# Perceiver layer on eight cores: the FFN bias as a column added in gelu, four gelus, a spectral product in halves, and TensorE's dummies tied to search steps

## The chip, the cores and the metric

One Trainium2 chip, eight cores, one program on all of them; each core has its own two of the sixteen sequences. The metric is the device time in microseconds of the slowest core; each figure for the kernel before is from one run, and the median of three stands for it. The profile is one execution, read with its own time.

## What is computed

A layer of three parts: cross attention with a top-32 choice and a long convolution (S4D) by Fourier transform, a small self attention, and a mixture of eight experts. What the change touches is the first part:

```python
attn = top-k(32) softmax over 512 context rows, mean over 4 heads
c_t  = attn @ V
x  = layernorm(x_text) ; x = x * (1 + gate * scale_in) + gate * shift_in     # FiLM from c_t
y  = irfft(rfft(x) * rfft(K)) + x * D_skip                                   # S4D
y  = y * (1 + gate * scale_out) + gate * shift_out
xt = x_text + y
h  = layernorm(xt, g_ffn, b_ffn)
h  = gelu(h @ W1 + b1) @ W2 + b2
xt = layernorm(xt + h, g_norm_out, b_norm_out)
```

## The kernel before, in words

Per core there are 64 tokens (2 sequences of 32) and 2 x 512 context rows. Nothing is looped over HBM: 17 loads are issued at the start (the experts' weights last) and all work is written out by hand, engine by engine, with semaphores; the order of the lines of an engine's block is its order of execution.

TensorE (`pe`, from L717) has little to do until the experts. Between its products it runs dummies, `keep_warm(n)` (L722): bf16 products of a constant 128 x 128 tile with itself. `pulse(name, value, n)` (L727) waits for a semaphore and then runs n of them, so that they are spread over another engine's work. The ones of `search_step` follow VectorE's search (`largest`, `strike`, L494 to L515: sixteen steps of finding the eight largest and striking them out, for the two sequences in turn).

The stretch of the first change: after the products for `winc` (L786) and `wvf` (L787), `bias_hidden(half)` (L766) puts the FFN's bias into the two banks `ps_hid`, ahead of the product that is later accumulated onto it (L855): for each of the four blocks k of 128 hidden units one product of `w1` with `b_ffn` as a broadcast column, one product of a row of `b1` with a row of ones (one active row), and five dummies. Then `xg` (L795), four dummies, and the products of attention for sequence 0 and 1 (L803), each with dummies behind it, and the context products (L812), `uT` (ScalarE), FiLM (L818, L819).

VectorE multiplies the search's result (`prob`, L528), makes most terms of the S4D kernel (L543), then `xf` (L555), `spec` (L566: both halves, real and imaginary, in one operation on 256 columns), `yf` and `xt` (L570, L572), the layer norm's statistics. ScalarE (from L972) does the exponentials (L1042), copies from PSUM by the helper `copy` (L976), `headsel` (L1052), sums of terms (L1059), then `shift0`, `xt0` (L1076, L1078), a load of gelu's table, and gelu on each half (L1084). GpSimd (from L1132) does other terms, `xtF` (L1209) and `w2c` (L1212), and the powers of the norms.

An f32 product shows in the trace as two matmul instructions (passes).

Of the kernel before, what the change touches and what calls it, by code (L numbers as in the profile page):

```python
# [18 lines left out]
ALU = mybir.AluOpType  # L19
# [88 lines left out]
SMALL, NSMALL = pack({"s4": 4 * NS, "log_dt": 1, "powers": NP_, "D_skip": 1, "mod_gate": 1, "g_in": 1, "g_ffn": 1, "b_ffn": 1,  # L108
# [5 lines left out]
ROW0, NROW0 = pack({"b1": HID, "bq": D, "bk": D, "bv": D})  # L114
# [39 lines left out]
def perceiver_layer(nc, ap):  # L154
    with ExitStack() as ctx:
# [17 lines left out]
        ps_hid = [ps_att, ps_y]  # L173
# [3 lines left out]
        ps_tokens = ps_score[0]  # L177
        ps_base = ps_film
# [40 lines left out]
        def col(name):  # L219
            return small[:, SMALL[name]]  # L220
# [4 lines left out]
        def first_row(name):  # L225
# [9 lines left out]
        diag_in = sb("diag_in", [D, D])  # L235

# [138 lines left out]
            "in_wg in_wu in_wd ones_set mask_ready tmask_ready "  # L375
            "xcT_ready xcT_sb q_ready qbd_ready qk_ready qk_sb score_ready "
            "rep_ready scale_ready negmax_ready rden_ready search_step den_ready exp_ready prob_ready selmask_ready headsel_ready attn_ready attnT_sb u_ready uT_sb "
            "var_in_ready rs_in_ready negmean_ready shift0_ready xt0_ready diag_in_ready xg_ready xnb_ready xb_ready film_in_ready film_out_ready film_sb xtF_ready "
# [7 lines left out]
            "s4_dt s4_dta s4_turn s4_kfr s4_rounded s4_kround s4_kang s4_mag s4_fold s4_cs s4_squares s4_abs s4_inv s4_G s4_Gb s4_Z s4_P s4_base s4_terms s4_sums s4_first s4_skip s4_K s4_KT s4_KT_sb s4_KF XF_sb "  # L386
            "w2sum_ready w2mean_ready w2c_ready wvf_ready wvf_sb winc_ready winc_sb won_sb "
            "dve_step pool_step"
# [34 lines left out]
        def _(dve):  # L423
# [136 lines left out]
            v.tensor_reduce(w2sum[:], w2, AX_X, ALU.add).then_inc(s["w2sum_ready"], 1)  # L560
            dve.wait_ge(s["w2sum_ready"], 1)
            v.tensor_scalar(w2mean[:], w2sum[:], 1.0 / D, None, ALU.mult).then_inc(s["w2mean_ready"], 1)

            dve.wait_ge(s["s4_KF"], 1)
            dve.wait_ge(s["XF_sb"], 1)
            v.tensor_tensor(spec[:], ps_fin[:, 2 * D:].rearrange("p (i d) -> p i d", i=2), XF[:].unsqueeze(1).broadcast_to([P, 2, D]), ALU.mult).then_inc(s["specprod_ready"], 1)  # L566
# [150 lines left out]
        def _(pe):  # L717
# [148 lines left out]

            mm(ps_w[:, 0:TOK], first_row("bq"), ones[:, 0:TOK], start=True, stop=False)
# [105 lines left out]
        def _(act):  # L973
# [5 lines left out]

            loads = list(range(TABLE_LOADS))  # L980
# [35 lines left out]
            a(kround[:, high, :], kfr[:, high, :], ACT.Copy, bias=ROUNDER).then_inc(s["s4_rounded"], 1)  # L1016
            act.wait_ge(s["s4_rounded"], 1)
# [14 lines left out]
            a(tmask[:], tmask_u8[:], ACT.Copy, scale=1.0 / H).then_inc(s["tmask_ready"], 1)  # L1032
            act.wait_ge(s["tmask_ready"], 1)
# [273 lines left out]
```

## Time and profile before

| | |
|---|---|
| three runs | 70.30, 70.39, 70.55 us |
| the profiled execution | 70.38 us; span of its slowest core 68.5 us |
| spans of the cores | 61.5 to 68.5 us |
| busy, core 2 | PE 63.5, VectorE 42.5, ScalarE 34.2, GpSimd 25.1 us |
| TensorE's granted clock, core 2, 40 slices | `9999999999965555555558999999999999999996` |

The page is that of core 2, the slowest. The last row has one digit for each fortieth of the span, in tenths of 2.4 GHz. PE's busy time counts dummies too, so 93% busy says nothing of its load; what is to be read is which wait ends last, and at what clock each stretch ran.

### The profile page before, as it was taken

The page shows a single profiled execution, that of the slowest core. Times are in us where ns is not written, and L with a number is a line of the kernel's source. Part 1 is how long each engine was busy: PE and PEld are TensorE (multiplying, and loading weights), DVE is VectorE, ACT ScalarE, POOL GpSimd, SP SyncE. Part 2 cuts the span into 40 slices and gives each one's busy share as a digit, 9 for nine tenths or more (in the row PEclk, how much of TensorE's full clock was granted, in tenths as well). Part 3 has the DMA queues.
Part 4 walks back from the last instruction along what each step waited for, and adds up shares of the span by engine and source line. Part 5 has one row for each costly group of instructions (what it writes and reads, how often), then busy time and mean ns, then how long its engine had stood idle before and what let it go on. Part 6 is the DMA issues. An engine that isn't in the chain of part 4 may idle for free.

```text
span 68.5 us, 1445 instructions; the slowest of 8 cores (61.5 to 68.5 us)
## 1 busy us (share of the span) xinstructions
PE 63.5 (93%) x504; PEld 46.8 (68%) x504; DVE 42.5 (62%) x175; ACT 34.2 (50%) x113; POOL 25.1 (37%) x39
## 2 busy tenths in 40 slices
PE   5999999989999999999999999999999999988920
PEld 5999569667878999945867887777333372776510
DVE  4347689999999980025216768156749937983330
ACT  0816999999995406332940181122444358354200
POOL 1005985999999930000353203500200003034230
PEclk9999999999965555555558999999999999999996
DMA  0967598999999899999940000000000000000000
GB/s 0 187 153 214 29 225 257 254 327 332 326 373 335 301 349 344 335 344 335 373 191 0 0 0 0 10 0 0 0 0 0 0 0 0 0 5 10 0 0 19
DMA packets 2207, 9.64 MB, mean 141 GB/s; under 512 B 404, under 2 KB 1045, under 8 KB 1816
## 3 DMA queue, kind: packets, MB, share of 16 engines
q1 hardware_dynamic: 1976, 9.38, 44.0%
q10 hardware_dynamic: 224, 0.17, 2.0%
q8 instruction: 4, 0.07, 0.4%
q14 instruction: 3, 0.02, 0.1%
HBM read 9.52 MB, written 0.03 MB: 139 GB/s over the span
## 4 chain that ended last, share of the span: by engine, by line
PE 70%; DVE 13%; DMA 6%; issue 3%; ACT 2%; POOL 1%; ACTq 1%; DVEq 0%
PE ps_film L725 9%; DMA small<-in_small 6%; PE ps_score L916 6%; PE ps_q L725 5%; PE ps_score L803 5%; DVE R L501 4%; PE ps L725 4%; PE ps_q L812 4%; PE ps_score L764 3%; PE ps_y L933 3%; DVE top L497 3%; PE ps_film L916 3%; PE ps_score L831 2%; PE ps L863 2%; PE ps_w L839 2%
## 5 line engine op out<-in xcount | busy, mean ns | idle before, releaser
L725 PE MATMUL ps_film<-const-bfloat16-1.0 128*128 128x128 bf16 x184 | 16.8, 250 | 1.1 <-PEq L1300 0.8
L725 PEld LDWEIGHTS ps_film<-const-bfloat16-1.0 128*128 128x128 bf16 x184 | 13.8, 115 | 3.8 <-issue 2.2
L985 ACT ACT_TABLE_LOAD x5 | 6.4, 1283 | 2.0 <-issue 1.9
L1144 POOL TENSOR_TENSOR rsz<-msz,halfneg 128x1 f32<-128x1 f32 x4 | 2.2, 557 | 11.8 <-ACT junk L1111 11.8
L916 PE MATMUL ps_score<-wg,hT 128*64 128x512 f32 x16 | 4.3, 618 | 0.1
L725 PE MATMUL ps_q<-const-bfloat16-1.0 128*128 128x128 bf16 x36 | 4.4, 274 | 0.0
L653 DVE SCALAR_TENSOR_TENSOR sg<-th,ps_score 128x512 f32<-128x512 f32 x4 | 2.8, 688 | 2.4 <-ACT th L1101 2.3
L501 DVE MATCH_REPLACE8 R<-top,R 128x512 f32<-128x512 f32 x6 | 4.0, 675 | 0.0
L1101 ACT ACTIVATE th<-ps_score,rhalf 128x512 f32<-128x512 f32 x4 | 2.7, 682 | 2.4 <-PE ps_score L916 1.4
L543 DVE SCALAR_TENSOR_TENSOR terms<-Z,ps_film 128x128 f32<-128x128 f32 x18 | 3.9, 278 | 0.0
L1144 POOL TENSOR_TENSOR rs<-vare,halfneg 64x1 f32<-64x1 f32 x3 | 1.6, 546 | 6.0 <-DVE squared L590 4.1
L497 DVE MAX8 top<-R 128x8 f32<-128x512 f32 x6 | 3.8, 679 | 0.0
L1209 POOL TENSOR_TENSOR xtF<-xt,film_out 64x128 f32<-64x128 f32 x1 | 0.4, 446 | 9.2 <-ACT xt L1078 9.2
L803 PE MATMUL ps_score<-headsel,prob 128*128 128x32 f32 x16 | 3.7, 397 | 0.0
L803 PEld LDWEIGHTS ps_score<-headsel,prob 128*128 128x128 f32 x16 | 3.7, 334 | 0.0
L725 PEld LDWEIGHTS ps_q<-const-bfloat16-1.0 128*128 128x128 bf16 x36 | 3.2, 132 | 0.6 <-issue 0.3
L1203 POOL TENSOR_TENSOR terms<-Z,Pb 128x512 f32<-128x512 f32 (+1 forms) x4 | 3.4, 861 | 0.2
L555 DVE TENSOR_TENSOR xf<-xnb,ps_score 64x128 f32<-64x128 f32 x1 | 0.3, 278 | 5.0 <-PE ps_score L818 5.0
L1169 POOL TENSOR_TENSOR Z<-cs,mag 128x512 f32<-128x512 f32 (+1 forms) x3 | 3.3, 1088 | 0.3 <-ACT cs L1012 0.3
L1059 ACT ACTIVATE terms<-terms 128x128 f32<-128x128 f32 x10 | 3.0, 298 | 0.7 <-POOL terms L1203 0.7
L725 PE MATMUL ps<-const-bfloat16-1.0 128*128 128x128 bf16 x31 | 2.9, 246 | 0.0
L812 PE MATMUL ps_q<-attnT,ctxG 128*96 128x32 f32 x16 | 2.7, 345 | 0.0
(275 smaller groups left out, 140.9 us busy)
## 6 DMA issues: line engine op xcount, KB each, us to landing
wg<-in_wg SPq DMA_DIRECT2D x1, 2048.0 KB, 16.2
wu<-in_wu SPq DMA_DIRECT2D x1, 2048.0 KB, 21.3
wd<-in_wd SPq DMA_DIRECT2D x1, 2048.0 KB, 26.1
wpack<-in_wpack SPq DMA_DIRECT2D x1, 816.0 KB, 8.6
rows<-in_rows SPq DMA_DIRECT2D x1, 516.0 KB, 10.6
ctxT<-in_ctxT SPq DMA_DIRECT2D x2, 192.0 KB, 4.6
ctxG<-in_ctxG SPq DMA_DIRECT2D x1, 384.0 KB, 8.8
wlater<-in_wlater SPq DMA_DIRECT2D x1, 324.0 KB, 9.8
```

What stands on the lines that cost most here:

```text
L497: v.max(top[:, b, r * LANES:(r + 1) * LANES], src).then_inc(s["search_step"], 1)
L501: v.match_replace(R[:, b, :], top[:, b, r * LANES:(r + 1) * LANES], src, TAKEN).then_inc(s["search_step"], 1)
L543: last = v.scalar_tensor_tensor(terms[:, tap, :], Z[:, slot(i)].rearrange("p c n -> p (c n)"), 1.0, ps_base[:, b * 2 * NS:(b + 1) * 2 * NS ...
L725: mm(idle[:, 0:P], unit, unit, start=True, stop=True)
L803: last = mm(ps_score[b][:, c * T:(c + 1) * T], prob[:, b, c * P:(c + 1) * P], headsel[:, b, :], start=True, stop=True)
L812: last = mm(ps_q[0:DV, P + b * T:P + (b + 1) * T], ctxG[:, b, c, :], attnT[:, b, c, :], start=(c == 0), stop=(c == GC - 1))
L916: last = mm(ps[j % 2][i * TOK:(i + 1) * TOK, :], hT[:, 0, :], w[:, 2 * j + i, :], start=True, stop=True)
L985: a(nothing[:, n:n + 1], ones[:, 0:1], func)
L1059: a(terms[:, tap, :], terms[:, tap, :], ACT.Copy, accum_out=K[:, tap:tap + 1]).then_inc(s["s4_sums"], 1)
L1144: g.tensor_tensor(dst, src, halfneg[0:dst.shape[0], 0:dst.shape[1]], ALU.pow).then_inc(s[done], 1)
L1169: return g.tensor_tensor(Z[:, part.start + 1:part.stop + 1], cs[:, part], mag[:, part, :].unsqueeze(2).broadcast_to([P, k, 2, NS]), ALU.mult)
L1203: g.tensor_tensor(terms[:, i * BASE + part[0]:i * BASE + part[1], :], z, Pb[:, part[0]:part[1]].rearrange("p b c n -> p b (c n)"), ALU.mul ...
```

## The change

The bias of the hidden layer, `W1^T b_ffn + b1`, is made as a column per partition (128 x 4) in a corner of `ps_w`, copied to `bias` by ScalarE, and added by gelu's own bias operand. The hidden products then start their banks themselves, one bank for each of four blocks, with one gelu each. The dummies that stood within the bias block go to the search steps 11 to 16, and there are more. The spectral product is made in two operations, with the kernel's two transforms in two banks. `shift0` is computed earlier, and some semaphores are merged into counters (`act_step`, `dve_step`). `b1` moves from the load `row0` to `small`.

```diff
-        ps_hid = [ps_att, ps_y]
+        ps_hid = [ps_att, ps_y, ps_score[1], ps_w]
+        ps_freq = [ps_fin, ps_y]
...
 VectorE
-            v.tensor_reduce(w2sum[:], w2, AX_X, ALU.add).then_inc(s["w2sum_ready"], 1)
-            dve.wait_ge(s["w2sum_ready"], 1)
+            step(v.tensor_reduce(w2sum[:], w2, AX_X, ALU.add))
...
-            dve.wait_ge(s["s4_KF"], 1)
             dve.wait_ge(s["XF_sb"], 1)
-            v.tensor_tensor(spec[:], ps_fin[:, 2 * D:].rearrange("p (i d) -> p i d", i=2), XF[:].unsqueeze(1).broadcast_to([P, 2, D]), ALU.mult).then_inc(s["specprod_ready"], 1)
+            for i in range(2):
+                dve.wait_ge(s["s4_KF"], i + 1)
+                v.tensor_tensor(spec[:, i, :], ps_freq[i][:, 2 * D:3 * D], XF[:], ALU.mult).then_inc(s["specprod_ready"], 1)
...
 TensorE
-            def bias_hidden(half):
-
-                for c in range(HC // 2):
-                    k = half * HC // 2 + c
-                    mm(hidden(k), w1[:, k * P:(k + 1) * P], col("b_ffn").broadcast_to([P, TOK]), start=(c == 0), stop=False)
-                    mm(hidden(k), first_row("b1")[:, k * P:(k + 1) * P], ones[:, 0:TOK], start=False, stop=False)
-                    keep_warm(PULSE - 1, ps_q[:, 3 * P:])
...
+            column = ps_w[:, 3 * D:3 * D + HC]
+            pe.wait_ge(s["in_const"], 16)
+            mm(column, ident, col("b1"), start=True, stop=False)
+            for k in range(HC):
+                last = mm(column[:, k:k + 1], w1[:, k * P:(k + 1) * P], col("b_ffn"), start=False, stop=(k == HC - 1))
+            last.then_inc(s["bias_ready"], 1)
             spare = ps_q[:, 3 * P:]
             pe.wait_ge(s["scale_ready"], 2)
-            pe.wait_ge(s["in_row0"], 16)
-            for half in range(2):
-                bias_hidden(half)
+            keep_warm(PULSE, spare)
+            for i in range(11, 15):
+                pulse("search_step", i, PULSE, spare)
             pe.wait_ge(s["diag_in_ready"], 1)
             pe.wait_ge(s["winc_sb"], 1)
+            pe.wait_ge(s["bias_sb"], 1)
             mm(ps_w[0:TOK, 0:D], xcT[:], diag_in[:], start=True, stop=True).then_inc(s["xg_ready"], 1)
             keep_warm(4, spare)
+            pulse("search_step", 15, PULSE + 1, spare)
+            pulse("prob_ready", 1, PULSE, spare)
...
-                keep_warm(8 if b == 0 else 4, spare)
+                keep_warm(10 if b == 0 else 6, spare)
...
             for i in range(2):
-                last = mm(ps_fin[:, (2 + i) * D:(3 + i) * D], taps[:, i, :], KT[:], start=True, stop=True)
-            last.then_inc(s["s4_KF"], 1)
+                mm(ps_freq[i][:, 2 * D:3 * D], taps[:, i, :], KT[:], start=True, stop=True).then_inc(s["s4_KF"], 1)
...
-            pe.wait_ge(s["specprod_ready"], 1)
             for i in range(2):
+                pe.wait_ge(s["specprod_ready"], i + 1)
                 last = mm(ps_w[0:TOK, D:2 * D], inverse[:, i, :], spec[:, i, :], start=(i == 0), stop=(i == 1))
...
             for k in range(HC):
-                last = mm(hidden(k), w1[:, k * P:(k + 1) * P], xhT[:], start=False, stop=(k % (HC // 2) == HC // 2 - 1))
-                if k % (HC // 2) == HC // 2 - 1:
-                    last.then_inc(s["up_ready"], 1)
+                mm(ps_hid[k][:, 0:TOK], w1[:, k * P:(k + 1) * P], xhT[:], start=True, stop=True).then_inc(s["up_ready"], 1)
...
             for k in range(HC):
-                if k % (HC // 2) == 0:
-                    pe.wait_ge(s["gelu_ready"], k // (HC // 2) + 1)
+                pe.wait_ge(s["gelu_ready"], k + 1)
                 last = mm(ps_set[0:TOK, 0:D], hg[:, k, :], w2c[:, k, :], start=(k == 0), stop=(k == HC - 1))
             last.then_inc(s["down_ready"], 1)
+            pe.wait_ge(s["in_row0"], 16)
...
 ScalarE
+            copy(bias[:], ps_w[:, 3 * D:3 * D + HC], "bias_ready", "bias_sb")
             copy(winc[:], ps_w[:, 2 * D:3 * D], "winc_ready", "winc_sb")
...
+            act.wait_ge(s["rs_in_ready"], 1)
+            act.wait_ge(s["negmean_ready"], 1)
+            shifted = mark(a(shift0[:], negmean[:], ACT.Copy, scale=rs_in[:, 0:1]))
             sum_terms(0, range(2))
...
-            act.wait_ge(s["rs_in_ready"], 1)
-            act.wait_ge(s["negmean_ready"], 1)
-            a(shift0[:], negmean[:], ACT.Copy, scale=rs_in[:, 0:1]).then_inc(s["shift0_ready"], 1)
-            act.wait_ge(s["shift0_ready"], 1)
+            need(shifted)
             a(xt0[:], x[:], ACT.Identity, bias=shift0[:], scale=rs_in[:, 0:1]).then_inc(s["xt0_ready"], 1)
             load_table(ACT.Gelu)
-            for i in range(2):
-                act.wait_ge(s["up_ready"], i + 1)
-                part = slice(i * HC // 2, (i + 1) * HC // 2)
-                a(hg[:, part].rearrange("p k t -> p (k t)"), ps_hid[i][:, 0:HC // 2 * TOK], ACT.Gelu).then_inc(s["gelu_ready"], 1)
+            for k in range(HC):
+                act.wait_ge(s["up_ready"], k + 1)
+                a(hg[:, k, :], ps_hid[k][:, 0:TOK], ACT.Gelu, bias=bias[:, k:k + 1]).then_inc(s["gelu_ready"], 1)
```

## Rows read from the trace of the kernel before

**Rows 1.** List of cores: span, mean granted TensorE clock.

```profile
core 1: 62.1 us, clock 0.999
core 2: 68.5 us, clock 0.866
...
core 6: 68.4 us, clock 0.867
```

**Rows 2.** Windows, core 2: stretch, its length, busy us of each engine (instructions), clock, DMA.

```profile
16.00:19.00 3.00, 3.00 (x30) 2.59 (x28) 2.89 (x8) 2.99 (x8) 2.92 (x4) 1.00 1.05 347
19.00:20.00 1.00, 1.00 (x10) 0.84 (x8) 1.00 (x4) 1.00 (x6) 1.00 (x1) 0.73 0.97 344
20.00:24.00 4.00, 4.00 (x27) 3.50 (x24) 3.96 (x28) 2.15 (x12) 3.84 (x6) 0.50 0.99 322
...
36.00:38.00 2.00, 2.00 (x22) 1.61 (x20) 1.36 (x6) 0.00 (x0) 0.91 (x2) 0.87 0.00 0
```

**Rows 3.** Windows, core 1.

```profile
20.00:24.00 4.00, 4.00 (x49) 3.72 (x46) 3.96 (x26) 2.88 (x18) 3.84 (x6) 1.00 1.02 330
```

**Rows 4.** Timeline of TensorE, core 2: start us, duration us, then the instructions.

```profile
15.96 0.33 PE L770 MATMUL ps_att<-small,wpack 128*128 128x64 f32 x2
16.22 0.43 PE L771 MATMUL ps_att<-ones,row 1*128 1x64 f32 x2
16.58 0.46 PE L725 MATMUL ps_q<-const-bfloat16-1.0 128*128 128x128 bf16 x5
...
21.19 1.86 PE L803 MATMUL ps_score<-headsel,prob 128*128 128x32 f32 x8
22.87 1.04 PE L725 MATMUL ps_q<-const-bfloat16-1.0 128*128 128x128 bf16 x8
```

**Rows 5.** Timeline, core 1, attention to `xf`.

```profile
20.78 1.03 PE L803 MATMUL ps_score<-headsel,prob 128*128 128x32 f32 x8
...
21.64 0.63 PE L725 MATMUL ps_q<-const-bfloat16-1.0 128*128 128x128 bf16 x8
...
23.21 1.49 PE L812 MATMUL ps_q<-attnT,ctxG 128*96 128x32 f32 x16
...
25.78 0.28 DVE L555 TENSOR_TENSOR xf<-xnb,ps_score 64x128 f32<-64x128 f32 x1
```

**Rows 6.** Timeline of ScalarE, core 1.

```profile
12.14 0.15 ACT L1020 ACTIVATE negscale_x<-ps_q 128x2 f32<-128x2 f32 x1
...
18.04 0.25 ACT L978 ACTIVATE winc<-ps_w 128x128 f32<-128x128 f32 x1
...
21.44 0.31 ACT L1059 ACTIVATE terms<-terms 128x128 f32<-128x128 f32 x1 [0.48 <-POOL terms L1203]
```

**Rows 7.** Timeline, core 1, from the taps to `xt`.

```profile
27.39 0.29 ACT L1076 ACTIVATE shift<-negmean,rs_in 64x1 f32<-64x1 f32 x1
...
27.49 0.76 PE L725 MATMUL ps_film<-const-bfloat16-1.0 128*128 128x128 bf16 x10
27.59 0.42 DVE L566 TENSOR_TENSOR spec<-ps_score,XF 128x256 f32<-128x256 f32 x1 [0.41 <-PE ps_score L831]
...
28.17 0.65 PE L839 MATMUL ps_w<-spec,const 128*64 128x128 f32 x4
...
28.70 1.03 POOL L1212 TENSOR_TENSOR w2c<-wlater,w2mean 128x512 f32<-128x512 f32 x1
...
29.18 0.70 DVE L572 TENSOR_TENSOR xt<-yf,xtF 64x128 f32<-64x128 f32 x1
```

**Rows 8.** Timeline, core 2, `xt`.

```profile
36.02 0.28 DVE L572 TENSOR_TENSOR xt<-yf,xtF 64x128 f32<-64x128 f32 x1
```

**Rows 9.** Timeline, core 1, the FFN.

```profile
32.02 0.66 PE L855 MATMUL ps_att<-xhT,wpack 128*128 128x64 f32 x4
...
32.72 0.28 ACT L1084 ACTIVATE hg<-ps_att 128x128 f32<-128x128 f32 x1 [3.00 <-PE ps_att L855]
...
33.14 1.06 PE L863 MATMUL ps<-w2c,hg 128*64 128x128 f32 x8
```

More of the change, by code:

```diff
@@ L107 @@
 FIRST, NFIRST = pack({"wq": D, "wkT": DV, "headmask": H})
-SMALL, NSMALL = pack({"s4": 4 * NS, "log_dt": 1, "powers": NP_, "D_skip": 1, "mod_gate": 1, "g_in": 1, "g_ffn": 1, "b_ffn": 1,
+SMALL, NSMALL = pack({"s4": 4 * NS, "log_dt": 1, "powers": NP_, "D_skip": 1, "mod_gate": 1, "b1": HC, "g_in": 1, "g_ffn": 1, "b_ffn": 1,
                       "in_norm": 1, "out_norm": 1})
@@ L113 @@
 LATER, NLATER = pack({"wout": D, "w2": HC * D, "wrT": E})
-ROW0, NROW0 = pack({"b1": HID, "bq": D, "bk": D, "bv": D})
+ROW0, NROW0 = pack({"bq": D, "bk": D, "bv": D})
 ROWS, NROWS = pack({"b2": D, "b_in": D, "g_out": D, "b_out": D, "eb": E, "enorm": PAIRS * D})
@@ L235, in perceiver_layer @@
         diag_in = sb("diag_in", [D, D])
+        bias = sb("bias", [P, HC])
         ones = sb("ones", [1, P])
@@ L374, in perceiver_layer @@
             "in_query in_first in_x in_small in_ctx0 in_ctx1 in_mask in_tmask in_token in_const in_w in_wlater in_ctxg in_rows in_row0 in_bfilm "
-            "in_wg in_wu in_wd ones_set mask_ready tmask_ready "
+            "in_wg in_wu in_wd ones_set mask_ready "
             "xcT_ready xcT_sb q_ready qbd_ready qk_ready qk_sb score_ready "
             "rep_ready scale_ready negmax_ready rden_ready search_step den_ready exp_ready prob_ready selmask_ready headsel_ready attn_ready attnT_sb u_ready uT_sb "
-            "var_in_ready rs_in_ready negmean_ready shift0_ready xt0_ready diag_in_ready xg_ready xnb_ready xb_ready film_in_ready film_out_ready film_sb xtF_ready "
+            "var_in_ready rs_in_ready negmean_ready xt0_ready diag_in_ready xg_ready xnb_ready xb_ready film_in_ready film_out_ready film_sb xtF_ready "
             "xf_ready spec_ready specprod_ready conv_ready xt_var xt_rs xt_ready xt_dev_ready xtT_ready xtT_sb xt_factor xhT_ready up_ready gelu_ready "
@@ L385, in perceiver_layer @@
             "acc_ready accT_ready accT_sb mso_ready rso_ready out_ready x3_ready stored "
-            "s4_dt s4_dta s4_turn s4_kfr s4_rounded s4_kround s4_kang s4_mag s4_fold s4_cs s4_squares s4_abs s4_inv s4_G s4_Gb s4_Z s4_P s4_base s4_terms s4_sums s4_first s4_skip s4_K s4_KT s4_KT_sb s4_KF XF_sb "
-            "w2sum_ready w2mean_ready w2c_ready wvf_ready wvf_sb winc_ready winc_sb won_sb "
-            "dve_step pool_step"
+            "s4_dt s4_dta s4_turn s4_kfr s4_kround s4_kang s4_mag s4_cs s4_squares s4_abs s4_inv s4_G s4_Gb s4_Z s4_P s4_base s4_terms s4_sums s4_first s4_skip s4_K s4_KT s4_KT_sb s4_KF XF_sb "
+            "w2mean_ready w2c_ready wvf_ready wvf_sb winc_ready winc_sb bias_ready bias_sb won_sb "
+            "act_step dve_step pool_step"
         ).split()
@@ L740, in factor_rows @@
                 mm(ps_q[:, 0:TOK], rs[:, i:i + 1].broadcast_to([TOK, P]), ident_tok, start=True, stop=True).then_inc(s[done], 1)
-            def hidden(k):
-                half, c = divmod(k, HC // 2)
-                return ps_hid[half][:, c * TOK:(c + 1) * TOK]
             keep_warm(WARM["start"])
@@ L978, in copy, with mark, need @@
                 a(dst, src, ACT.Copy, **kw).then_inc(s[done], 1)
+            steps = [0]
+            def mark(ins):
+                steps[0] += 1
+                ins.then_inc(s["act_step"], 1)
+                return steps[0]
+            def need(value):
+                act.wait_ge(s["act_step"], value)
             loads = list(range(TABLE_LOADS))
@@ L1008, in turned_angles @@
                 act.wait_ge(s["s4_kang"], n + 1)
-                a(fold[:, part, :], kang[:, part, :], ACT.Abs).then_inc(s["s4_fold"], 1)
+                folded = mark(a(fold[:, part, :], kang[:, part, :], ACT.Abs))
                 a(cs[:, part, 1, :], kang[:, part, :], ACT.Sin, scale=2 * SIN_MAX)
-                act.wait_ge(s["s4_fold"], n + 1)
+                need(folded)
                 a(cs[:, part, 0, :], fold[:, part, :], ACT.Sin, bias=quarter[:], scale=-2 * SIN_MAX).then_inc(s["s4_cs"], 1)
@@ L1015, in _ @@
             act.wait_ge(s["s4_kfr"], 1)
-            a(kround[:, high, :], kfr[:, high, :], ACT.Copy, bias=ROUNDER).then_inc(s["s4_rounded"], 1)
-            act.wait_ge(s["s4_rounded"], 1)
+            need(mark(a(kround[:, high, :], kfr[:, high, :], ACT.Copy, bias=ROUNDER)))
             a(kround[:, high, :], kround[:, high, :], ACT.Copy, bias=-ROUNDER).then_inc(s["s4_kround"], 1)
@@ L1031, in _ @@
             act.wait_ge(s["in_tmask"], 16)
-            a(tmask[:], tmask_u8[:], ACT.Copy, scale=1.0 / H).then_inc(s["tmask_ready"], 1)
-            act.wait_ge(s["tmask_ready"], 1)
+            need(mark(a(tmask[:], tmask_u8[:], ACT.Copy, scale=1.0 / H)))
             for b in range(BC):
@@ L1245, in layouts @@
         "s4": s4, "log_dt": column(f["xattn_log_dt"]), "powers": k["powers"], "D_skip": column(f["xattn_D_skip"]),
-        "mod_gate": column(f["xattn_mod_gate"]), "g_in": column(f["xattn_g_norm_in"]), "g_ffn": column(f["xattn_g_ffn"]), "b_ffn": column(f["xattn_b_ffn"]),
+        "mod_gate": column(f["xattn_mod_gate"]), "b1": f["xattn_b1"].reshape(HC, P).T, "g_in": column(f["xattn_g_norm_in"]), "g_ffn": column(f["xattn_g_ffn"]), "b_ffn": column(f["xattn_b_ffn"]),
         "in_norm": column(f["ffn_in_norm_w"]), "out_norm": column(f["ffn_out_norm_w"]),
@@ L1262, in layouts @@
         "wlater": packed(LATER, weights),
-        "row0": packed(ROW0, {"b1": f["xattn_b1"][None], "bq": f["attn_bq"][None],
+        "row0": packed(ROW0, {"bq": f["attn_bq"][None],
                               "bk": f["attn_bk"][None], "bv": f["attn_bv"][None]}),
```

## Prediction

> **What bounds the kernel now.** I read the list of cores first [rows 1]. The time is that of the slowest core, and the eight are not alike: six take 61.5 to 62.1 us, cores 2 and 6 take 68.5 and 68.4, and these two alone have a mean granted clock near 0.87. So the 70.38 us of this execution (the three runs: 70.3 to 70.55) are set by what two cores lose and six don't.
>
> Next the stretches of core 2 [rows 2]. The granted clock is 1.00 until 19 us, 0.73 in 19 to 20, so it fell from 2.4 to 1.2 GHz near 19.5 (half of it gone for 0.54 of that us), stays at 0.50, and is 0.87 in 36 to 38, so it rose near 36.5. In 20 to 24 us TensorE begins 27 matmuls where core 1 at full clock begins 49 [rows 3]. The loss is 68.5 - 62.1 = 6.4 us over 17 us of low clock, 0.38 us per low us.
>
> What did TensorE do before the fall? Its timeline [rows 4]: from 15.96 to about 20 us it ran `bias_hidden`, four times the group of an f32 product of `w1` with a broadcast column (two passes of 64 columns), an f32 product with one active row (two passes again) and five bf16 dummies. TensorE shows as busy for 3.00 of 3.00 us there [rows 2], so it was not idleness that preceded the fall but work of this kind: in each group of 0.98 us, 0.4 us are dummies, the rest short f32 passes. On core 1 the same group ran 0.25 us later and the clock stayed; no row shows why the one core falls and the other doesn't, so this stretch is near the edge on all of them.
>
> Then, on a core with full clock, what path sets the end, since the change must be priced there too. On core 1: search on VectorE, the attention products, `xf` at 25.78 [rows 5], taps, `spec`, inverse transform, `xt`, layer norm, FFN [rows 7, 9], attention, experts.
>
> **The change part by part.**
>
> *Bias block out, column in.* Out go 16 f32 passes and 20 dummies (16.2 to 20.2 us on core 1). In come 10 f32 passes over 4 or 1 columns: their price is a load of 128 x 128 f32 weights each. The nearest row is the eight such passes with 32 columns in 1.03 us [rows 5], 0.12 each with the last one's tail off: 1.15 us; the other end is half of the 0.33 to 0.43 us that the old pairs took [rows 4], 0.2 each, 2 us. I take 1.15. Then come 6 + 4 x 6 = 30 dummies. One more dummy at full clock costs 0.06 us ((0.76 of ten [rows 7] - 0.63 of eight [rows 5]) / 2 = 0.065), so 1.8 us. Their waits are for steps 11 to 14; the search steps cost VectorE about 0.65 us, and step 14 falls near 18.4, before the last group is due. So the product `xg` is reached near 16.2 + 1.15 + 1.8 = 19.2 on core 1, instead of 20.17. It now also waits for `bias_sb`: behind it on TensorE stand `xg` and both attention products. The copy of 128 x 4 is like the 0.15 us copy of 128 x 2 [rows 6], stands behind the two exponentials and ahead of `winc` (18.04), and is done by 18.25: no stall, about 0.9 us to spare. `winc`, `wvf` and the first `headsel` move by 0.15 us, which the waits of their readers cover.
>
> *Does the clock stay?* Between `wvf` and `xg` TensorE now runs one quiet 1.15 us and 1.8 us of unbroken full-size dummies, and 17 more between `xg` and the first attention product (4, 7 and 6; before 4). In the old stretch from 15.96 to the fall at 19.5 core 2 had 15 dummies with 14 or 15 short f32 passes; in the same 3.5 us it now has 34. That is the reason why I expect no fall on cores 2 and 6, and it is worth 6.4 us. Later on nothing is taken from TensorE, so a core that kept its clock from 20 us on should keep it still.
> The Trainium skill speaks against this step ("TensorE: Matmul & The Clock Gate", "Why this matters for your kernels"): a drop in mid-kernel is avoided by leaving TensorE no idle gap between bursts. By that rule the fall here would have had nothing to end, as no gap stood before it; the trace differs from the rule, 3.00 us busy of 3.00 and then a fall, and a result by the rule is a rival below.
>
> *More dummies around attention.* 13 after `xg`, 2 after each attention product. On core 1: `xg` done 19.5, 17 dummies 1.0, so the first attention product at 20.55 to 20.65 rather than 20.78 (its `headsel` comes at 20.45). Then +4 x 0.06 = +0.24: the context product (23.21, [rows 5]) moves by +0.1, and with it `uT` and `xf`. Ends: 0, since VectorE's terms end at 25.65 anyway, and +0.9, if the ten passes cost 2 us. I take +0.1.
>
> *`shift0` moved ahead.* 0.29 us of ScalarE [rows 7] leave the stretch after `film_out` and go between `headsel` and the first sum of terms, where ScalarE idles 0.48 us for GpSimd [rows 6]: hidden; without that cover it costs 0.29 on the sums. `xt0` then starts 0.3 earlier, and so do `xtF` and `w2c` on GpSimd. That matters: on core 1 `xt` took 0.70 us (29.18 to 29.88) beside `w2c` (28.70 to 29.73) [rows 7]; on core 2, with `w2c` over, the same operation took 0.28 [rows 8]. With `w2c` ending at 29.42 instead of 29.73, `xt` ends at 29.57: -0.31. If `xt` is only slowed while both run (0.42 more for 0.55 of overlap), the overlap left is 0.24 and the gain 0.24; the far end is 0. I take -0.3.
> The Trainium skill ("SBUF — State Buffer", "SBUF: two separate sides") states that VectorE with two SBUF inputs and GpSimd lock one shared port pair against each other for a whole instruction; by it the gain is the 0.31, by mere slowing 0.24. The trace agrees with the lock: `xt` ended 0.15 us after `w2c` did.
>
> *Spectral product in halves.* `spec` (0.42 us, over at 28.01) is followed by the inverse product at 28.17 [rows 7]. Between the taps and that product TensorE has ten dummies, from 27.49, 0.06 each: they end at 28.1 by themselves. So the earlier first half is hidden behind dummies: 0 to -0.15, taken -0.05. If the dummies weren't there it would be some 0.3.
>
> *Four gelus.* Before, four passes (from 32.02), gelu at 32.72, the down product at 33.14 [rows 9]. Now the first two passes suffice: gelu near 32.44, over by 32.75 (a half-width one costs at most the old 0.28, plus what its per-partition bias costs; 0.31 taken). TensorE's eight passes run to 32.97, so the down product starts there, -0.17. Its four pairs come every 0.26 us; the gelus come every 0.25 or so, paced by the passes: no stall. If each needed its full 0.31 in turn, the last would be ready at 33.7 and still in time for the fourth pair (33.75). Ends -0.2 and +0.2; taken -0.15.
>
> *The rest* is priced at nothing: semaphores merged on VectorE and ScalarE, the wait for `row0` (landed long before), and 2 KB more in the load of `small`, which core 2 waits for (137 KB in 4.35 us: at most +0.1).
>
> **Sum**, with core 1 as the slowest core once none falls: 62.1 + 0.1 - 0.3 - 0.05 - 0.15 = 61.7 us of span. Around the span lie 70.38 - 68.5 = 1.9 us. Forecast 63.6 us. Its own range: all gains at their far ends 63.3, all losses 65.1, but these don't come together; with the spread of the slowest core's start some 63.0 to 64.4.
>
> **The rivals.**
> *Late fall.* The clock is kept at 19.5 and lost further on: cores 2 and 6 pass the sparse stretch of the layer norms and the FFN at full clock for the first time, 6 us earlier than now. For it: nobody has seen these two there. Against: six cores pass it at 1.00. The experts' 512-column products soon follow, so a fall would last 3 to 7 us; at 0.38 us per us that is 1.3 to 2.6, in the middle 63.6 + 1.9 = 65.5 us.
> *The fall has another cause*, so the change doesn't do what its first part would: two cores still fall near 19.5. They have then passed `xg`, so the 13 new dummies run at half clock: a dummy costs 0.05 more there (1.04 against 0.63 for eight [rows 4, 5]), 0.11. Core 2: `xg` 18.9, four dummies to 19.45, 13 x 0.11 = 1.4, first attention product at 20.85 instead of 21.19; +4 x 0.11 after: +0.1. With `xt` free of `w2c` there already and the gelus' -0.15: 70.3 us, no change. The skill's idle-gap rule would lead here.
> *Slower: the fall moves ahead.* The ten passes with 1 to 4 columns are the quietest stretch TensorE has had. If the clock falls right behind them (core 2: 17.1) and returns at the same place of the program, 2.4 us more are low: +0.9 us, 63.6 + 6.4 + 0.9 = 70.9 us. It decides if these 1.15 us weigh more than the dummies on both sides of them; against it, dummies and the 512-column product for `wvf` stand right before and 30 dummies right after.
>
> **How the numbers follow.** Forecast 0.77 (the fall follows this stretch on both cores and nowhere else), late fall 0.09, another cause 0.08, fall ahead 0.06. The range leaves out the last two and takes in the late fall with the ends of the terms: 63.0 to 66.3. Faster by over 0.3% (about what a measurement of this kernel can tell from no change): forecast, late fall and a little of the third, 0.88; within 0.3%: 0.05; slower: 0.07.
>
> **What would show it.** Right: all eight cores at a clock of 0.98 or more and within 1 us of each other; `xg` near 19.2; `xt` near 0.4 us long; four gelus 0.25 us apart, the first before 32.2; the inverse product starting right after its dummies. Wrong: a core with 0.50 in any stretch from 6 to 56 us. The forecast falls with the first part alone; all the others together are worth 0.4 us.

## The result, and the profile after

| | before | after |
|---|---|---|
| executions beside one another | 70.30, 70.34, 70.39, 70.55 us | 63.79, 63.83, 63.99, 65.03 us |
| median | 70.37 us | 63.91 us |
| profiled execution: time, slowest span | 70.38, 68.5 us | 65.03, 63.2 us |
| spans of the cores in it | 61.5 to 68.5 us | 60.8 to 63.2 us |

A fifth execution of the kernel after took 64.32 us. The ratio of the two, taken over executions that nothing else disturbed, is 0.9095 (0.9043 to 0.9148). All four executions of the kernel before have a time that, in the further ones below, goes only with a core that lost its clock. The forecast was 63.6, the range 63.0 to 66.3. The profiled execution is the slowest of the four, for a reason that is seen below.

The list of cores of the kernel after (span, mean granted clock) answers to [rows 1]:

```profile
core 1: 60.8 us, clock 0.979
core 2: 62.0 us, clock 1.000
...
core 6: 61.2 us, clock 0.979
core 7: 63.2 us, clock 0.979
```

The four cores left out read 0.986 to 0.996. No core has lost its clock in mid-kernel; core 2, with 68.5 us before, takes 62.0. Core 7 is the slowest, and not by a fall. The windows of core 2 after (columns as in [rows 2]) cover the stretches where it fell before:

```profile
16.00:19.00 3.00, 3.00 (x39) 2.76 (x38) 3.00 (x9) 2.99 (x7) 2.92 (x3) 1.00 1.00 355
19.00:20.00 1.00, 1.00 (x15) 0.72 (x13) 0.89 (x3) 1.00 (x6) 1.00 (x2) 1.00 0.98 328
20.00:24.00 4.00, 4.00 (x54) 3.89 (x51) 3.96 (x27) 3.38 (x17) 3.84 (x5) 1.00 0.99 334
```

39 matmuls begin in 16 to 19 us, where there were 30 [rows 2], and 54 in 20 to 24 where there were 27 on the fallen core and 49 on one at full clock [rows 3]. The timeline of core 2 after, from the column to `xt` and the FFN, answers to [rows 4 to 9]:

```profile
16.42 0.28 PE L779 MATMUL ps_w<-small,const 128*128 128x4 f32 x2
16.56 1.03 PE L781 MATMUL ps_w<-small,wpack 128*128 128x1 f32 x8
17.45 1.92 PE L727 MATMUL ps_q<-const-bfloat16-1.0 128*128 128x128 bf16 x30
18.35 0.15 ACT L973 ACTIVATE bias<-ps_w 128x4 f32<-128x4 f32 x1
19.30 0.43 PE L791 MATMUL ps_w<-diag_in,xcT 128*64 128x128 f32 x2
19.67 1.17 PE L727 MATMUL ps_q<-const-bfloat16-1.0 128*128 128x128 bf16 x17
20.80 1.05 PE L801 MATMUL ps_score<-headsel,prob 128*128 128x32 f32 x8
21.23 0.29 ACT L1068 ACTIVATE shift<-negmean,rs_in 64x1 f32<-64x1 f32 x1
...
26.07 0.28 DVE L557 TENSOR_TENSOR xf<-xnb,ps_score 64x128 f32<-64x128 f32 x1 [0.21 <-PE ps_score L816]
...
27.77 0.76 PE L727 MATMUL ps_film<-const-bfloat16-1.0 128*128 128x128 bf16 x10
...
28.46 0.65 PE L836 MATMUL ps_w<-spec,const 128*64 128x128 f32 x4
28.65 1.03 POOL L1216 TENSOR_TENSOR w2c<-wlater,w2mean 128x512 f32<-128x512 f32 x1
29.14 0.28 DVE L572 TENSOR_TENSOR yf<-ps_w,film_out 64x128 f32<-64x128 f32 x1 [0.94 <-PE ps_w L836]
29.46 0.37 DVE L574 TENSOR_TENSOR xt<-yf,xtF 64x128 f32<-64x128 f32 x1
...
31.98 0.43 PE L852 MATMUL ps_att<-xhT,wpack 128*128 128x64 f32 x2
...
32.45 0.31 ACT L1088 ACTIVATE hg<-ps_att,bias 128x64 f32<-128x64 f32 x1 [2.78 <-PE ps_att L852]
32.68 0.31 ACT L1088 ACTIVATE hg<-ps_y,bias 128x64 f32<-128x64 f32 x1
...
32.90 0.31 ACT L1088 ACTIVATE hg<-ps_score,bias 128x64 f32<-128x64 f32 x1
...
33.02 1.09 PE L857 MATMUL ps<-w2c,hg 128*64 128x128 f32 x8
```

The column's ten passes take 1.03 us (16.42 to 17.45), the thirty dummies 1.85, `xg` starts at 19.30. `xt` takes 0.37 us. The gelus come 0.22 us apart. The 30 dummies ran in 1.92 us and the 17 in 1.17, without a pause between them: each search step and the first `prob` that they wait for had been there by then, on all eight cores. So the waits of the dummies didn't spread them here; their number alone filled the time.

Core 7's 63.2 us come from its first ten microseconds. Its timeline of TensorE:

```profile
5.67 0.66 PE L752 MATMUL ps_q<-xcT,first 128*128 128x64 f32 x2 [0.80 <-DMA first<-in_first]
6.12 1.49 PE L727 MATMUL ps_film<-const-bfloat16-1.0 128*128 128x128 bf16 x12
```

and the same on core 2:

```profile
4.39 0.39 PE L752 MATMUL ps_q<-xcT,first 128*128 128x64 f32 x2
4.61 0.87 PE L727 MATMUL ps_film<-const-bfloat16-1.0 128*128 128x128 bf16 x12
```

The load `first` was 1.28 us later, and twelve dummies took 1.49 us in place of 0.87, near the price of half clock (eight in 1.04, [rows 4]). The windows give core 7 a granted clock of 1.00 here too, so only these durations show it. This lateness, not a fall, set the profiled time.

### The profile page after: what moved, and what is told of

The parts are those of the page before. It is cut to its first block, busy times and chain, and to the rows that moved or that the text cites. A ratio compares the mean times of both kernels' runs of the same rounds, so it can differ in the third digit from the quotient of the medians.

```text
span 63.2 us, 1490 instructions; the slowest of 8 cores (60.8 to 63.2 us)
## 1 busy us (share of the span) xinstructions
PE 57.5 (91%) x525; PEld 42.1 (67%) x525; DVE 42.8 (68%) x176; ACT 34.9 (55%) x116; POOL 24.9 (39%) x39
## 4 chain that ended last, share of the span: by engine, by line
PE 70%; DVE 12%; DMA 7%; issue 3%; ACT 2%; POOL 1%; SPq 1%; DVEq 0%
PE ps_film L727 12%; DMA first<-in_first 7%; PE ps_score L911 7%; PE ps_q L727 6%; DVE R L503 4%; PE ps L727 4%; PE ps_y L928 3%; DVE top L499 3%; PE ps_score L761 3%; PE ps_score L801 3%; PE ps_film L911 3%; PE ps_q L810 2%; PE ps L857 2%; PE ps_q L755 1%; PE ps_w L781 1%
## 5 line engine op out<-in xcount | busy, mean ns | idle before, releaser
L727 PEld LDWEIGHTS ps_q<-const-bfloat16-1.0 128*128 128x128 bf16 x63 | 4.0, 103 | 0.2 <-issue 0.2
L1153 POOL TENSOR_TENSOR ca<-small 128x256 f32<-128x256 f32 x1 | 0.7, 723 | 5.8 <-DMA small<-in_small 5.8
L1148 POOL TENSOR_TENSOR rhalf<-qms,halfneg 128x1 f32<-128x1 f32 x1 | 0.6, 567 | 5.4 <-DVE qms L646 5.4
L928 PEld LDWEIGHTS ps_y<-wd,prT 128*64 128x64 f32 x32 | 1.8, 137 | 1.0 <-issue 1.0
L928 PE MATMUL ps_y<-wd,prT 128*64 128x128 f32 x32 | 2.1, 275 | 0.2 <-DVE zw L666 0.2
L928 PE MATMUL ps_w<-wd,prT 128*64 128x128 f32 x32 | 2.2, 276 | 0.0
```

What stands on the lines that cost most here:

```text
L727: mm(idle[:, 0:P], unit, unit, start=True, stop=True)
L928: last = mm(ps_z[j % 2][i * TOK:(i + 1) * TOK, 0:D], prT[:, j % 2, c, i * TOK:(i + 1) * TOK], wd[:, 2 * j + i, c, :], start=(c == 0), stop ...
L1148: g.tensor_tensor(dst, src, halfneg[0:dst.shape[0], 0:dst.shape[1]], ALU.pow).then_inc(s[done], 1)
```

## The experiments

The kernels below were timed on four chips (e2 to e5 on one, e6 to e10, e11 to e13, e14), each beside the kernel before, and the kernel after was not run again beside them. This gave 37 further executions of the kernel before. **They changed the picture of the kernel before**: in 24 of the 37 one to three cores had a clock below 0.9 (43 cores in all, cores 0 to 7 each at least once), and the time was 70.1 to 72.8 us; in 13 none had, and the time was 64.0 to 66.0 us (64.04, 64.13, 64.24, 64.37 the lowest, median 65.18). So each core falls now and then, and not cores 2 and 6 always. That the fallen cores lost their clock at the bias block in these executions too is inferred: their mean clock is 0.865 to 0.872, as that of cores 2 and 6 in the one that was profiled.

Since the slowest of eight cores is a coarse measure, I also give for each kernel the median span of all cores whose mean clock is 0.97 or more, over all executions. For the kernel before it is 62.0 us (61.8, 61.9, 61.9, 62.1 on the four chips), for the kernel after 61.55 (all 40 cores of its five executions). As the kernel before differs by up to 0.3 us between chips, so small a difference between kernels on different chips shows nothing by itself; distances within a trace, such as from `xf` to the end of `xt`, agree within 0.02 us on all cores at full clock. Times outside the span are 1.8 us.

**Only the density of the bias block (e2).** The kernel before with ten dummies in each of its four bias groups:

```diff
-                    keep_warm(PULSE - 1, ps_q[:, 3 * P:])
+                    keep_warm(2 * (PULSE - 1), ps_q[:, 3 * P:])
```

> The kernel before with ten dummies in place of five in each of the four groups of the bias block; everything else is as before. My theory is that the clock of some cores falls because TensorE does too little dense work in that block: with 20 more dummies no core falls, at the price of 20 x 0.06 = 1.2 us on the way to attention, less 0.1 of slack: 62.1 + 1.1 + 1.9 = 65.1 us. The rival that the f32 passes with one row or with broadcast columns bring the fall about by themselves, however many dummies stand between them: two or more cores still fall, 70.4 + 1.1 or a little more, 71 to 72 us.

Measured: 66.64 us (65.28 to 68.33, four executions); no core fell at or behind the block, 32 of 32 (31 by a mean clock of 0.979 and more, the last by its windows), where the kernel before lost one in 4 of its 7 executions on the same chip. The spans' median is 63.0, that is 62.0 and the price of twenty dummies. The time is 1.5 us over the 65.1 expected, since the slowest core took 63.4 to 66.5 us. Its window (core 2) and one core of its list:

```profile
14.00:20.00 6.00, 5.79 (x59) 4.72 (x59) 5.89 (x17) 5.97 (x14) 5.84 (x5) 1.00 1.03 332
20.00:24.00 4.00, 4.00 (x46) 3.59 (x43) 3.96 (x26) 2.19 (x12) 3.84 (x6) 1.00 0.99 322
```

```profile
core 7: 66.5 us, clock 0.962
```

Core 7 lost its clock elsewhere, from 10.3 to 13.7 us, behind an idle gap of TensorE of 1.82 us ahead of the scores. Such a gap doesn't always bring a fall: in the same place core 0 of e4 and core 6 of e12 stood idle as long and kept their clock (means 0.991 and 0.979):

```profile
8.37 1.98 PE L761 MATMUL ps_score<-ctxT,qk 97*128 97x512 f32 x4 [2.05 <-DVE qk L487]
...
9.58 1.98 PE L761 MATMUL ps_score<-ctxT,qk 97*128 97x512 f32 x4 [1.77 <-DVE qk L487]
```

The same short f32 passes stand in the block, with twice the dummies among them, and the fall behind it is gone: so the passes as such don't bring it about, and with more full work between them the clock stays. With the kernel before's odds, four executions without a fall there come by chance with (3/7)^4, 3%.

**The column without its dummies (e5, e3).** e5 is the kernel after with as many dummies as before (24 in place of 47 from the column to attention, 8 and 4 around attention), e3 with 18 there:

```diff
-            keep_warm(PULSE, spare)
+            keep_warm(4, spare)
             for i in range(11, 15):
-                pulse("search_step", i, PULSE, spare)
+                pulse("search_step", i, 4, spare)
...
-            pulse("search_step", 15, PULSE + 1, spare)
-            pulse("prob_ready", 1, PULSE, spare)
...
-                keep_warm(10 if b == 0 else 6, spare)
+                keep_warm(8 if b == 0 else 4, spare)
```

> The changed kernel with exactly as many dummies as before the change: 20 between the column and xg (4 and 4 x 4), 4 after xg, 8 and 4 behind the attention products. So the old passes are gone and no dummy is added. If the f32 passes counted for something, this stretch is as empty as the old block or emptier and cores fall: 69 to 71 us. If removing them is the cure, 63.7 us and no core falls.

> The changed kernel with 2 dummies where it has 6 after the column, at steps 11 to 14 and at the first probability, and 2 for 7 at step 15: 18 dummies instead of 47 between wvf and the attention product. Dense-work theory: this stretch is now emptier than the old block and some cores fall in most executions, at 70 to 71 us. The rival that taking away the old passes is what cured it: no core falls, 63.7 to 63.9 us, as the dummies left out hid behind the search.

Measured: e5 72.69 us (68.55 to 76.45), where the kernel before has a median of 70.06 on the same chip; e3 74.26 us (70.36 to 78.27). Both are slower than expected (69 to 71 and 70 to 71 us). The two lowest of e5 are 1.071 (1.049 to 1.092) of the two lowest of before, in which no core fell. In e5 only 13 of 48 cores kept their clock, in e3 5 of 32. The windows of e5's core 2, and its first attention product:

```profile
18.00:20.00 2.00, 0.80 (x8) 0.48 (x7) 1.85 (x7) 1.94 (x8) 1.92 (x3) 1.00 1.00 328
20.00:22.00 2.00, 2.00 (x18) 2.00 (x18) 2.00 (x13) 1.59 (x10) 2.00 (x2) 0.69 1.03 336
22.00:24.00 2.00, 2.00 (x14) 2.00 (x14) 2.00 (x20) 0.71 (x6) 1.86 (x5) 0.50 0.99 340
```

```profile
19.93 1.12 PE L799 MATMUL ps_score<-headsel,prob 128*128 128x32 f32 x8 [1.20 <-ACT headsel L1055]
```

Taking out the bias block and leaving its dummies' number as it was is worse than no change: `xg` is done earlier, TensorE then has nothing until `headsel`, and the clock falls there. So the column is no cure; the 23 more dummies, which fill this wait, are. Here a gap of 1.20 us does precede the fall; e5 and e3 therefore don't tell a gap from sparse work, which e2 does. Nor does the gap decide by itself: in the same execution core 1 waited 0.92 us there and fell later (0.84 in 22 to 24 us), cores 0 and 7 waited 0.94 and 0.97 us and kept their clock. In two of e3's executions two cores took 76 us; the one read was at half clock from 21 to beyond 46 us.

**`shift0` back in its old place (e4).**

```diff
-            act.wait_ge(s["rs_in_ready"], 1)
-            act.wait_ge(s["negmean_ready"], 1)
-            shifted = mark(a(shift0[:], negmean[:], ACT.Copy, scale=rs_in[:, 0:1]))
             sum_terms(0, range(2))
...
-            need(shifted)
+            act.wait_ge(s["rs_in_ready"], 1)
+            act.wait_ge(s["negmean_ready"], 1)
+            need(mark(a(shift0[:], negmean[:], ACT.Copy, scale=rs_in[:, 0:1])))
```

> The changed kernel with shift0 back where it was, right before xt0. Port theory (xt waits for w2c to end on GpSimd): w2c starts and ends 0.3 us later, xt is over 0.3 us later, 64.2 us. Slowing theory (xt is only slower while both run): 0.24. Rival that the slack is elsewhere (yf decides): xt moves by less than 0.1, 63.9 us. No core falls in either.

Measured: 64.71 us (64.07 to 65.57), 32 of 32 cores at full clock, the spans' median 61.85, 0.30 more than after's on another chip. On this chip the two lowest executions, without a fallen core, are 0.997 (0.992 to 1.003) of the two lowest of before. The timeline of its core 2:

```profile
28.59 1.04 POOL L1215 TENSOR_TENSOR w2c<-wlater,w2mean 128x512 f32<-128x512 f32 x1
...
29.07 0.70 DVE L574 TENSOR_TENSOR xt<-yf,xtF 64x128 f32<-64x128 f32 x1
```

`xt` is 0.70 us long again and ends 4.09 us after `xf` started, as before; after it is 3.76. Both times it ends about 0.15 us behind `w2c`.

**Fewer dummies ahead of the inverse product (e6), and the halves undone on top (e7).**

```diff
-            keep_warm(6)
-            pulse("XF_sb", 1, 4)
+            keep_warm(2)
+            pulse("XF_sb", 1, 2)
```

e7 has this and the wait for both transforms ahead of the first half:

```diff
+            dve.wait_ge(s["s4_KF"], 2)
             for i in range(2):
-                dve.wait_ge(s["s4_KF"], i + 1)
```

> The changed kernel with 2 and 2 dummies between the taps and the inverse product, where it has 6 and 4. Theory: these dummies hold the inverse product back, and only without them is the half-by-half spec worth anything. The product starts as soon as the first half is there, 0.35 to 0.4 us earlier; xt gains less, since it then waits for w2c on GpSimd, which this doesn't move: 0.1 to 0.2 us. Median of the cores' spans 61.4 for 61.55, 63.7 us, no core falls. Rival: yf decides alone, the full 0.35: 61.2. Other rival: the stretch is then too empty and cores fall near 31 us: 66 us.

> As the last, but VectorE waits for both transforms of the kernel before either half of spec. If the halves are what lets the inverse product start early, it starts 0.2 us later than with the short row of dummies alone; the cores' median span lies 0 to 0.1 above that one's, as xt waits for GpSimd anyway.

Measured: e6 64.43 us (63.66 to 65.31), spans' median 61.5; e7 64.56 (63.47 to 66.24), 61.4: no gain and no loss beside after's 61.55. Core 2 of e6, then of e7:

```profile
27.96 0.65 PE L836 MATMUL ps_w<-spec,const 128*64 128x128 f32 x4
28.51 1.03 POOL L1216 TENSOR_TENSOR w2c<-wlater,w2mean 128x512 f32<-128x512 f32 x1
...
28.97 0.72 DVE L574 TENSOR_TENSOR xt<-yf,xtF 64x128 f32<-64x128 f32 x1
```

```profile
28.02 1.03 POOL L1216 TENSOR_TENSOR w2c<-wlater,w2mean 128x512 f32<-128x512 f32 x1
...
28.66 0.54 DVE L574 TENSOR_TENSOR xt<-yf,xtF 64x128 f32<-64x128 f32 x1
```

With six dummies fewer the inverse product starts 2.04 us after `xf` in place of 2.39, `yf` 0.35 earlier, and `xt` starts earlier and is 0.72 us long: it ends 3.76 after `xf` in after, e6 and e7 alike. The gain of 0.1 to 0.2 us expected of e6 didn't come. The halves are worth 0.18 us to the inverse product (2.22 in e7) and nothing to `xt`. What holds `xt` is GpSimd's `w2c`, and its price is no fixed slowing (0.37, 0.54, 0.70, 0.72 us for one operation) but an end 0.15 us behind `w2c`'s. By the lock that the Trainium skill states ("SBUF — State Buffer", "SBUF: two separate sides") this is what should be seen, and the trace agrees: the end of `xt` follows that of `w2c` wherever it starts.

**Gelus in pairs (e8).**

```diff
-                act.wait_ge(s["up_ready"], k + 1)
+                act.wait_ge(s["up_ready"], 2 * (k // 2) + 2)
```

> The changed kernel with each gelu waiting for the pair of blocks it belongs to, as the two gelus did before. Theory of the prediction: the down product starts 0.17 us later or a little less (first gelu near 0.24 later, TensorE free 0.2 before that): cores' median span 61.65 to 61.7 for 61.55, about 64.0 us. Rival: four gelus cost as much as they give, no difference beyond 0.05.

Measured: 63.89 us (63.64 to 65.21), spans' median 61.6. From the start of the up product to the first gelu, the down product and the sum `xt` behind it: 0.69, 1.15, 2.25 us; after 0.47, 1.03, 2.16; before 0.70, 1.12, 2.21. The first gelu starts 0.23 us earlier than before, the last at 1.14 us, as the second of the two did before, and the sum 0.05 us earlier. The spans' medians (61.6, and 61.5 for e6 on the same chip) don't resolve so little.

**A longer start (e10).**

```diff
-WARM = {"start": 23, "xcT": 10, "q": 12, "qk": 10, "scores": 14}
+WARM = {"start": 23, "xcT": 16, "q": 12, "qk": 20, "scores": 14}
```

> The changed kernel with 16 for 10 dummies after the first product and 20 for 10 before the scores, where TensorE idles 0.8 us for a load and 1.2 us for VectorE. In the profiled execution of the changed kernel core 7 got its full clock at 9.3 us, the others between 3.7 and 6.5, and took 1.2 us more. Theory: that is the same effect at the other end of the kernel, and more dummies there take away such executions: every core within 62.4 us, no run over 64.5, best run unchanged at 63.8 to 63.9. Rival: late clocks have another cause and still come, and each core pays for the dummies, 0.1 to 0.6 us.

Measured: 64.22 us (64.06 to 64.77), the closest four executions of any kernel here, slowest core 62.9 us; but the spans' median is 61.9, where e6, e7 and e8 have 61.4 to 61.6 on the same chip. It costs some 0.3 to 0.5 us on every core and may bring fewer late ones; four executions are too few to say that it prevents them.

**`w2c` ahead of `xtF` on GpSimd (e11 to e14).** e11 has e6's dummies and `w2c` computed first; e12 adds 6 dummies at the start (`xcT` 16); e13 is e11 with 8 and 4 dummies around attention in place of 10 and 6; e14 is e13 with VectorE's wait for `xtF` behind `yf`. e11's edit and e14's:

```diff
+            pool.wait_ge(s["w2mean_ready"], 1)
+            g.tensor_tensor(w2c[:], w2, w2mean[:].unsqueeze(2).broadcast_to([P, HC, D]), ALU.subtract).then_inc(s["w2c_ready"], 1)
             pool.wait_ge(s["xt0_ready"], 1)
...
-            pool.wait_ge(s["w2mean_ready"], 1)
-            g.tensor_tensor(w2c[:], w2, w2mean[:].unsqueeze(2).broadcast_to([P, HC, D]), ALU.subtract).then_inc(s["w2c_ready"], 1)
```

```diff
-            dve.wait_ge(s["xtF_ready"], 1)
             dve.wait_ge(s["film_sb"], 1)
             step(v.tensor_tensor(yf[:], ps_w[0:TOK, D:2 * D], film_out[:, 0, :], ALU.mult))
+            dve.wait_ge(s["xtF_ready"], 1)
             v.tensor_tensor(xt[:], yf[:], xtF[:], ALU.add).then_inc(s["xt_ready"], 1)
```

> The changed kernel with w2c ahead of xtF on GpSimd, and the short row of dummies (2 and 2) between taps and inverse product. Port theory: xt has always ended 0.15 us after w2c; w2c now starts when w2mean is there (some 1.4 us after xf) and ends 2.5 after xf, xtF 2.9 to 3.0 after it, yf 3.0 after it, so xt takes its own 0.28 us again and ends 3.3 to 3.4 us after xf instead of 3.76: 0.4 us off, median of the cores' spans 61.15, runs from 63.3. Rival: the stretch where the dummies go is short of dense work, and cores fall: 66 us or more. Rival: xtF becomes what xt waits for, and less than 0.2 is left.

> As the last, with 16 for 10 dummies after the very first product alone. In the run with 16 and 20 no core got its clock late, but the median span rose by 0.35. If the 20 before the scores were what cost that, and the 16 what brought the clock, then: median 61.15 to 61.3, no run over 64.3. If the 16 cost it, 61.5; if they don't bring the clock, runs of 65 still come.

> As the first of the three, with 8 and 4 dummies behind the two attention products, as before the change, in place of 10 and 6. By the count the context product and xf come 0.1 to 0.2 us earlier, until VectorE's terms bound xf: median 61.05. If these four dummies are what keeps the clock there, cores fall at 20 to 24 us: 66 us and more in some runs.

> The kernel after with w2c taken before xtF on GpSimd, 2 and 2 dummies ahead of the inverse product in place of 6 and 4, the attention's dummies 8 and 4, and VectorE's wait for xtF moved from before yf to before xt. In the two runs that had w2c first, yf stood ready 2.7 us after xf and waited for xtF until 3.01. Theory: yf now starts 2.71 to 2.73 us after xf, xt at about 3.04 and ends 3.32 to 3.35 after xf in place of 3.60, so 0.28 us off every core: the median of the cores' spans 61.1 to 61.2 (61.4 with the wait before yf), the best execution about 63.2. Rival 1: another wait holds xt (xtF itself ends later than 2.97 after xf): less than 0.1 gained. Rival 2: the emptier stretch before the inverse product lets a core lose its clock: 66 or more in some executions.

| | median, range, executions | spans' median, before's on that chip | `xt` ends after `xf` |
|---|---|---|---|
| e11 | 64.84, 63.88 to 66.10, 6 | 61.6, 62.1 | 3.61 |
| e12 | 64.79, 63.84 to 66.08, 6 | 61.7, 62.1 | 3.60 |
| e13 | 64.12, 63.45 to 65.09, 6 | 61.4, 62.1 | 3.60 |
| e14 | 63.56, 63.13 to 66.96, 7 | 60.9, 61.8 | 3.31 |

The timeline of e13's core 2, then of e14's:

```profile
28.18 0.45 POOL L1216 TENSOR_TENSOR xtF<-xt,film_out 64x128 f32<-64x128 f32 x1
...
28.71 0.28 DVE L572 TENSOR_TENSOR yf<-ps_w,film_out 64x128 f32<-64x128 f32 x1 [0.87 <-PE ps_w L836]
29.03 0.28 DVE L574 TENSOR_TENSOR xt<-yf,xtF 64x128 f32<-64x128 f32 x1
```

```profile
27.64 0.45 POOL L1216 TENSOR_TENSOR xtF<-xt,film_out 64x128 f32<-64x128 f32 x1
...
27.89 0.28 DVE L571 TENSOR_TENSOR yf<-ps_w,film_out 64x128 f32<-64x128 f32 x1 [0.58 <-PE ps_w L836]
28.20 0.28 DVE L574 TENSOR_TENSOR xt<-yf,xtF 64x128 f32<-64x128 f32 x1
```

With `w2c` out of the way `xt` takes 0.28 us. But e11 gained 0.15 us and not the 0.4 expected: it was the rival in which `xtF` is waited for. In e11 and e13 `yf` started only when `xtF` had ended (28.63 in e13), though the trace names the inverse product; with the wait moved, `yf` runs beside `xtF` and `xt` ends 0.29 earlier, as expected. e12's extra start dummies again didn't keep late cores away (two of 63.3 and 63.4 us in its profiled execution). e13 against the fall-free executions of before on its chip is 0.977 (0.968 to 0.985). e14 has the lowest medians here, 0.9 us under before's cores on its chip and with a best execution of 63.13 us; for a ratio that chip gave too few fall-free executions of before (one of eleven). But one of its seven took 66.96 us, and its profile shows why. The timeline of TensorE on its core 6 (65.2 us, clock 0.948), and a window:

```profile
16.20 0.49 PE L775 MATMUL ps_w<-wpack,query 128*128 128x128 f32 x2 [1.74 <-DMA wpack<-in_wpack]
16.52 1.02 PE L776 MATMUL ps<-wpack 128*96 128x512 f32 x2
17.38 0.28 PE L779 MATMUL ps_w<-small,const 128*128 128x4 f32 x2
17.52 1.76 PE L781 MATMUL ps_w<-small,wpack 128*128 128x1 f32 x8
```

```profile
16.00:18.00 2.00, 1.80 (x9) 1.30 (x9) 2.00 (x5) 1.95 (x4) 1.92 (x2) 0.90 1.01 327
18.00:20.00 2.00, 2.00 (x16) 2.00 (x16) 0.91 (x2) 0.68 (x3) 1.92 (x3) 0.50 1.12 398
```

The load `wpack` was late, TensorE stood idle for 1.74 us, and the clock fell in the column's passes, 1.4 us behind the end of the gap (1.76 us for eight, 1.03 elsewhere) and came back near 24.4. The core took 4.2 us more than its neighbours' 61.0, the lateness of the load (about 1.4 us) included. The edits of e14 lie behind 19 us and can't be its cause; whether the kernel after does the same when `wpack` is late wasn't seen in its five executions. Of the 400 cores in 50 executions of the kernel after and of its variants with all its dummies from the column to attention, four have a clock below 0.97, in four executions (of these only e14's was profiled); the kernel before has 43 of 296 below 0.9.

## Why the prediction was right or wrong

*The fall of the clock* (6.4 us of the 6.8 forecast): right in its cause as far as the runs tell. The stretch of the bias block is the place, and too little full work in it the cause: e2 shows this with no gap in play. e5 shows only that the column without the added dummies doesn't keep the clock. That the dummies wait for search steps had no part in it, as they never had to wait. The rivals "another cause" and "the fall moves ahead" didn't happen; the second is real all the same, in one execution of e14, where a late load left a gap ahead of the column. The late fall was not seen; its price starts at 1.1 us, not 1.3 (3 us at 0.38), and nothing hangs on it.

*"Cores 2 and 6 fall"* was the step that failed. The working took one execution and three like times for a fixed state. It called the stretch near the edge on all cores, which the runs bear out, and still priced the fall as a loss that these two cores have each time. The falls are by chance: 24 of 37 further executions. The change is worth some 6.5 us where before has a fallen core. Where it has none, the difference is between medians of 65.18 and 63.99 us on different chips, and between the spans' medians 0.4; e4 and e13, set against such executions on their own chips, are 0.997 and 0.977. That all four executions of before had a fallen core was in part luck: at 24 in 37 the chance of it is some 18%, an estimate. With other executions of before in the comparison the ratio would be nearer to 1.

*Column and dummies* (+0.1, 0 to +0.9): about 0. The column took 1.03 us (estimate 1.15), `xg` came 2.88 us after the column's start (forecast 3.0), and the first attention product began 0.14 to 0.17 us ahead of the second `prob` on five of eight cores, where it was 0.14 behind it. The four dummies more around attention give most of that back: from that `prob` to `xf` it takes 5.07 to 5.35 us after, 5.14 before. e13 shows their price: 4.94 or 4.95 on six of its cores.

*`shift0`* (-0.3): `xt` ends 0.33 earlier relative to `xf` (e4 against after). The reading as a lock (0.31) held, that as slowing (0.24) didn't: e6 and e7 show it better, with three starts of `xt` and one end.

*Spectral halves* (-0.05): 0, hidden as said, but not only behind dummies. "If the dummies weren't there it would be some 0.3" is wrong: e6 took them away, and the 0.35 us ran into GpSimd's `w2c`. I had named that collision for `shift0` and not asked it again here.

*Four gelus* (-0.15): -0.05. The first gelu came at +0.47 (forecast +0.42; the sign "the first before 32.2" contradicts the prediction's own 32.44, and core 2 has 32.45), but the eight passes before the down product took 1.03 us, not the 0.95 reckoned, so it started 0.09 earlier and not 0.17; and the last gelu, over 0.41 us behind that start, lets its eight passes take 1.09 us in place of 1.06. Against pairs the gain is 0.09 (e8).

*The sum of the small terms*: 0 - 0.33 - 0 - 0.05 = -0.38, forecast -0.4; two of its terms were off by 0.1 in opposite directions, and it is luck that the sum fits better than they do. Added to before's median span of 62.0 it gives 61.6, measured 61.55; that is no test of it, as chips differ by 0.3 and the six cores of before at full clock on the first chip have a median of 61.75. The forecast of 63.6 stands 0.3 under the median, since core 1's 62.1 was taken for the slowest core, and the slowest of eight is often one with a late start (63.2 in the profiled execution). That is also why "within 1 us of each other" failed there (60.8 to 63.2), and the mark of 0.98 was set too fine: cores that never fell read 0.973 to 1.000.

## What to carry to other kernels

Where two of eight cores are slower at a lower clock, take several executions and ask which cores they are before pricing the loss: a fall by chance weighs on the time in proportion to how often one of eight has it. When work is taken off a lightly used TensorE, put enough filling in its place to last until the next product; taking out the work alone (e5) made the median 72.69 us, over the 70.06 of no change. Whether filling that waits for another engine's steps does better than the same number without waits isn't shown. Before shortening a chain, look for the operation of another engine on which its last step ends: six dummies fewer bought nothing until `w2c` was moved, and then one misplaced wait hid 0.29 of the 0.45 us that could be had.

## What the runs showed of the hardware

- A core can lose TensorE's full clock (2.4 to 1.2 GHz) with no idle gap ahead of it [rows 2], and whether it does differs from one execution to the next of one kernel, on any core.
- An idle gap of TensorE ahead of the scores was followed by a fall in one case (1.82 us) and by none in two others (1.77 and 2.05 us).
- The start varies too: on core 7 of the kernel after, a first load 1.28 us late and twelve dummies in 1.49 us, not 0.87, before about 9 us cost the slowest core 1.2 us beside core 2.
- One operation of VectorE on 64 x 128 (`xt`) took 0.37, 0.54, 0.70 or 0.72 us beside one of GpSimd (`w2c`), and ended 0.14 to 0.16 us behind it each time; with `w2c` over before it began, it took 0.28.
